# First attention of a four-stage block: scores from two 64-row halves of the array, and the last tile's output handed to the next stage

### What does this kernel compute?

```python
def _L0_xattn_ref(x, cond, Wq, bq, Wk, bk, Wv, bv, Wo, bo):
    HEADS, WINDOW = 8, 16          # C = 64 channels, hd = 8, T = 512
    q = einsum('oc,bct->bot', Wq, x) + bq
    k = einsum('oc,bct->bot', Wk, cond) + bk     # padded by 8 left, 7 right
    v = einsum('oc,bct->bot', Wv, cond) + bv     # padded likewise
    dots[b,h,t,w] = sum_d q[b,h,d,t] * k[b,h,d,t+w] * hd**-0.5
    attn = softmax(dots, axis=w)                 # 16 positions each
    out[b,h,d,t] = sum_w attn[b,h,t,w] * v[b,h,d,t+w]
    return einsum('oc,bct->bot', Wo, out) + bo
x = x + tanh(g_xattn[0]) * _L0_xattn_ref(layernorm(x), ctx_4096, ...)
x = x + tanh(g_ffn[0]) * _L0_ffn_ref(layernorm(x), ...)   # int4 rows, ternary weights
...
```

### What does the change do?

Scores: query copies now hold one of four channel groups each on all 128 partitions (masked by a per-partition scale), and only two masked copies of the keys are kept. A block of queries is two matmuls, one from rows 0 to 63 and one from rows 64 to 127, of 96 columns each, into two PSUM banks. Scores are issued for four blocks (two parts m) at once; the maximum, the subtraction and the exponential stay at one part each. The order of the output channels is rearranged to fit. The copies of keys fall from four to two for each tile.

Border: the loop runs two passes past the last tile. The last tile's weighing goes to the start of the first of them; its inversion, multiplication, projection by Wo, residual and row statistics are done in the first two passes of the first feed-forward. Ten instead of twelve tiles get their quantization factors before the feed-forward begins. The buffers handed over share memory with weights of the preparation and with later stages.

```diff
-            for h in range(Q4):
-                rows = slice(TB * h, TB * h + TB)
-                i = act.activation(a0.QD[rows, 0, :, h, :], pA[rows, :].rearrange("p (t c) -> p t c", t=NT),
-                                   ACT.Identity, bias=a0.bias[rows, 0:1])
+            for g in range(Q4):
+                i = act.activation(a0.QD[:, 0, :, g, :], pA[:, :].rearrange("p (t c) -> p t c", t=NT),
+                                   ACT.Identity, bias=a0.qb[:, g:g + 1], scale=a0.qmask[:, g:g + 1])
...
-            for r in range(R4):
-                i = act.activation(a0.KM[:, 0, r, LEFT:LEFT + D], pA[:, :], ACT.Identity, bias=a0.kb[:, r:r + 1], scale=a0.rmask[:, r:r + 1])
+            for v in range(2):
+                i = act.activation(a0.KM[:, 0, v, LEFT:LEFT + D], pA[:, :], ACT.Identity, bias=a0.kb[:, v:v + 1], scale=a0.kmask[:, v:v + 1])
...
+BANK = (0, 1, 2, 0, 2, 1, 0, 2)
...
-EARLY_Q, EARLY_N = N - 4, N - 1
+EARLY_Q, EARLY_N = N - 6, N - 1
...
             keep(self.win[rows, :], WIN - 1, [[-1, W0]], 1, NEG)
             keep(self.rmask[rows, :], 0, [[-HD0, R4]], 1, 0.0)
             keep(self.rmask[rows, :], HD0 - 1, [[HD0, R4]], -1, 0.0)
+            keep(self.qmask[rows, :], TB * (n % 2), [[-2 * HD0, Q4]], 1, 0.0)
+            keep(self.qmask[rows, :], 2 * HD0 - 1 - TB * (n % 2), [[2 * HD0, Q4]], -1, 0.0)
+        st.done(pool.tensor_tensor(self.kmask[:, :], self.rmask[:, 0:2], self.rmask[:, 2:4], ALU.add))
...
+class FirstAttentionOutput:
+
+
+    def __init__(self, nc, c):
+        sb = lambda n, s, dt=F32: c.enter_context(nc.sbuf_tensor("l0_" + n, s, dt))
+        sem = lambda n: c.enter_context(nc.semaphore("l0_" + n))
+        self.ternary = sb("ternary", [P, FJ * D], BF16)
+        words = self.ternary[:, :].bitcast(F32)
+        self.den, self.rec, self.yraw, self.yn = (words[:, n * D:n * D + D] for n in range(4))
+        self.wT, self.gbo = words[:, 4 * D:4 * D + P], words[:, 4 * D + P:4 * D + P + 1]
+        self.bias, self.cents, self.hotc = self.rec, self.yn[:, 0:D // 2], self.yn[:, D // 2:D]
+        self.cT, self.lnw = words[:, 4 * D + 2 * P:4 * D + 3 * P], words[:, 4 * D + 3 * P:4 * D + 3 * P + NCL]
+        self.rows = words[:, 4 * D + 3 * P + NCL:4 * D + 3 * P + NCL + 9 * N].rearrange("p (k n) -> p k n", k=9)
+        self.used, self.keep_c = words[:, FJ * D // 2 - 3 * NCL:FJ * D // 2 - NCL], words[:, FJ * D // 2 - NCL:]
+        self.inverted, self.normed, self.out_done, self.added, self.stat_ready = (
+            sem(n) for n in ("inverted", "normed", "out_done", "added", "stat_ready"))
...
-            def scores(it, a, m):
-                if m >= NBM:
-                    pe.wait_ge(exped, NM * it + m - NBM + 1)
-                elif not first(it, 1):
-                    pe.wait_ge(exped, NM * it - (NM - 1 - m) % NBM)
-                p = pM[m % NBM]
-                for i in range(2):
-                    t = 2 * m + i
-                    pe.matmul(p[:, i, :, :], QD[:, a, t, :, :].rearrange("p n t -> p (n t)"),
-                              KM[:, a, :, TB * t:TB * t + W0], start=(i == 0), stop=False, skip_group_check=True)
-                pe.matmul(p[:, :, :, :].rearrange("p i r c -> p (i r c)"), sh.identb[:, :],
-                          mask[:, :, :].rearrange("p a c -> p (a c)"), start=False, stop=False,
-                          skip_group_check=True).then_inc(scored, 1)
+            def scores(it, a, p):
+                if not (first(it, 1) and p == 0):
+                    pe.wait_ge(exped, NM * it + 2 * p - 1)
+                for i in range(R4):
+                    t = R4 * p + i
+                    for h in range(2):
+                        rows = slice(64 * h, 64 * h + 64)
+                        pe.matmul(pM[BANK[2 * p + h]][:, i, :, :], QD[rows, a, t, :, :].rearrange("p n t -> p (n t)"),
+                                  KM[rows, a, :, TB * t:TB * t + W0], start=(i == 0), stop=False, skip_group_check=True)
+                for h in range(2):
+                    pe.matmul(pM[BANK[2 * p + h]][:, :, :, :].rearrange("p i r c -> p (i r c)"), sh.identb[:, :],
+                              mask[:, :, :].rearrange("p a c -> p (a c)"), start=False, stop=False,
+                              skip_group_check=True).then_inc(scored, 1)
 
...
                 parts = {1: (0, 1), 2: (2, 3), 3: (4, 5), 4: (6, 7, 8), 5: (9, 10), 6: (11, 12), 7: (13, 14, 15, 16)}
+                if last(it - 1):
+                    for j in range(NJ):
+                        weigh(it - 1, s, j)
...
-                    if live(-1):
+                    if live(-1) and not last(it - 1):
                         for j in parts.get(m, ()):
                             weigh(it - 1, s, j)
                     if m == 7 and live(0):
                         lower(it, NM - 1)
-            over_tiles(pe, body, 0, 3)
+            over_tiles(pe, body, 0, 2)
 
...
-                dst = E[:, :, :].rearrange("p r (t c) -> p t r c", t=NT)[:, 2 * m:2 * m + 2, :, 0:W0]
-                act.activation(dst, pM[m % NBM][:, :, :, :], ACT.Exp, scale=HD0 ** -0.5).then_inc(exped, 1)
+                p, h = m // 2, m % 2
+                dst = E[:, :, :].rearrange("p r (t c) -> p t r c", t=NT)[:, R4 * p:R4 * p + R4, 2 * h:2 * h + 2, 0:W0]
+                act.activation(dst, pM[BANK[m]][:, :, :, :], ACT.Exp, scale=HD0 ** -0.5).then_inc(exped, 1)
 
...
                         for r in rs:
                             at = 64 * (r % 2) + TB
-                            i = act.activation(den[TB * r:TB * r + TB, :], pY[a][r // 2][at:at + TB, :], ACT.Copy)
+                            i = act.activation((o_in.den if last(t) else den)[TB * r:TB * r + TB, :], pY[a][r // 2][at:at + TB, :], ACT.Copy)
                         if rs[-1] == R4 - 1:
...
-                            rows = slice(TB * n, TB * n + TB)
-                            i = act.activation(QD[rows, s, :, n, :], pP[rows, :].rearrange("p (t c) -> p t c", t=NT),
-                                               ACT.Identity, bias=bias[rows, 0:1])
+                        for g in ns:
+                            i = act.activation(QD[:, s, :, g, :], pP[:, :].rearrange("p (t c) -> p t c", t=NT),
+                                               ACT.Identity, bias=qb[:, g:g + 1], scale=qmask[:, g:g + 1])
                         if ns[-1] == Q4 - 1:
                             i.then_inc(QD_ready, 1)
 
...
-                def copy_k(rs):
+                def copy_k(v):
                     if live(1):
-                        if rs[0] == 0:
+                        if v == 0:
                             act.wait_ge(k_done, it + 2)
-                        for r in rs:
-                            i = act.activation(KM[:, s, r, LEFT:LEFT + D], pP[:, :], ACT.Identity, bias=kb[:, r:r + 1], scale=rmask[:, r:r + 1])
-                        if rs[-1] == R4 - 1:
+                        i = act.activation(KM[:, s, v, LEFT:LEFT + D], pP[:, :], ACT.Identity, bias=kb[:, v:v + 1], scale=kmask[:, v:v + 1])
+                        if v == 1:
                             i.then_inc(KM_ready, 1)
...
                 if isinstance(it, int) and it == N:
                     qs.deviations(act, sh, 0, EARLY_Q, 0)
-                    qs.sums(act, sh, trash, 8, 9, 0)
-                if isinstance(it, int) and it == N + 1:
-                    qs.sums(act, sh, trash, 9, EARLY_Q, 0)
...
+                early_sums(4)
                 copy_y((2, 3))
                 if live(1):
                     act.wait_ge(v_done, it + 2)
                     if past(1, 1):
                         act.wait_ge(vT_ready, it + 1)
                     act.activation(v[:, LEFT:LEFT + D], pP[:, :], ACT.Identity, bias=bias[:, 2:3]).then_inc(v_copied, 1)
-            over_tiles(act, body, 0, 3)
+            over_tiles(act, body, 0, 2)
...
                         dve.wait_ge(out_done, t)
                     dve.tensor_tensor(yn[:, :], yraw[:, :], rec[:, :], ALU.mult).then_inc(normed, 1)
                 if isinstance(it, int) and it == N:
+                    dve.tensor_copy(o_in.wT, wT[:, 3, :])
+                    dve.tensor_copy(o_in.gbo, gbo[:, :])
                     qs.invert(dve, sh, 0, EARLY_Q, 0)
-                if isinstance(it, int) and it == N + 2:
...
-            over_tiles(dve, body, 0, 3, reach=2)
-
-
-def first_ffn(nc, io, sh, qs, norms, next_weights):
+            over_tiles(dve, body, 0, 2, reach=2)
...
                             pe.wait_ge(added, it - 2)
+                        else:
+                            pe.wait_ge(o_in.added, N)
                         for j in range(FJ):
...
                         transpose_x(it + 1, o)
+                    if ch == 1 and isinstance(it, int) and it == 1:
+                        pe.wait_ge(o_in.normed, N)
+                        pe.matmul(pD[:, :], o_in.wT, o_in.yn, start=True, stop=True).then_inc(o_in.out_done, 1)
                 if live(-1):
...
                         act.wait_ge(relu_done, n + 1)
```

(115 more changed lines are left out.)

11 lines of the change are left out of this document (3 added, 8 removed).

### What did one profiled run look like?

The page is one execution under the profiler, slowest core; times in us unless marked ns, Lnnn a source line. Parts: engine busy times, 40 slices in busy tenths (PEclk is TensorE's granted clock), DMA queues, the critical chain, the costliest instruction groups (busy, mean ns, idle before and its releaser), DMA issues. The chain is left out here.

```text
span 895.1 us, 17718 instructions
## 1 busy us (share of the span) xinstructions
PE 792.5 (89%) x6416; PEld 582.7 (65%) x6416; DVE 727.2 (81%) x1423; ACT 587.2 (66%) x1149; POOL 108.9 (12%) x121
## 2 busy tenths in 40 slices
PE   0458999999999997599999867999999999969997
PEld 0246777777777675355565546877878778748876
DVE  6957688788888878779999878998888889856678
ACT  1766787878787878497888735576676666754320
POOL 5013422342224222000000020000000000000000
PEclk9869999999999998699999979999999999987999
DMA  8800000000000000340000052000000000000004
GB/s 309 284 13 12 13 20 19 12 12 12 23 12 12 12 1 2 92 54 1 0 0 0 1 95 57 24 12 14 22 12 23 12 12 12 1 1 1 1 4 184
DMA packets 20176, 31.45 MB, mean 35 GB/s; under 512 B 5217, under 2 KB 6369, under 8 KB 20129
## 3 DMA queue, kind: packets, MB, share of 16 engines
q1 hardware_dynamic: 19632, 30.76, 11.8%
q10 hardware_dynamic: 336, 0.07, 0.0%
q0 software_dynamic: 160, 0.00, 0.0%
HBM read 26.63 MB, written 4.19 MB: 34 GB/s over the span
## 5 line engine op out<-in xcount | busy, mean ns | idle before, releaser
L793 DVE TENSOR_REDUCE a_nmax<-a_pM 128x8 fp32r<-128x384 f32 x128 | 69.4, 543 | 58.8 <-PE a_pM L609 58.6
L607 PE MATMUL a_pM<-a_KM,a_QD 128*128 128x192 f32 x512 | 115.2, 348 | 1.8 <-PEq L92 1.1
L594 POOL TENSOR_TENSOR a_VM<-a_vT,ones 32x544 f32<-32x544 f32 x64 | 87.1, 1361 | 191.2 <-PE a_pY L632 125.2
L632 PEld LDWEIGHTS a_pY<-a_ET,a_VM 128*64 128x64 f32 x2176 | 73.8, 140 | 49.3 <-issue 46.0
L607 PEld LDWEIGHTS a_pM<-a_KM,a_QD 128*128 128x128 f32 x512 | 83.1, 192 | 16.1 <-issue 9.5
L683 ACT ACTIVATE a_E<-a_pM 128x384 f32<-128x384 f32 x128 | 62.9, 492 | 40.3 <-PE a_pM L616 39.3
L632 PE MATMUL a_pY<-a_ET,a_VM 128*64 128x48 f32 (+2 forms) x2176 | 86.8, 227 | 2.2 <-ACT a_yraw L708 2.2
L801 DVE STREAM_TRANSPOSE a_ET<-a_E 128x1024 f32<-128x1024 f32 x64 | 78.2, 1222 | 1.2 <-ACT a_E L683 1.2
L1245 PE MATMUL a_pX<-a_xT,f0w 128*128 128x128 f32 x512 | 65.8, 284 | 0.8 <-DVE a_xT L1407 0.8
L1245 PEld LDWEIGHTS a_pX<-a_xT,f0w 128*128 128x128 f32 x512 | 62.8, 200 | 1.5 <-DVE a_xT L1407 1.2
L616 PE MATMUL a_pM<-a_nmax,a_identR 128*128 128x384 f32 x128 | 59.1, 462 | 3.3 <-DVE a_nmax L793 3.3
(11 more groups left out here) (326 smaller groups left out, 1750.1 us busy)
## 6 DMA issues: line engine op xcount, KB each, us to landing
a_ctx<-in_ctx SPq DMA_DIRECT2D x32, 256.0 KB
x<-in_x SPq DMA_DIRECT2D x4, 1024.0 KB, 9.6
out<-x SPq DMA_DIRECT2D x16, 256.0 KB, 2.0
w_raw_down<-in_L_ffn_w_down SPq DMA_DIRECT2D x4, 688.0 KB, 13.6
w_raw_gate<-in_L_ffn_w_gate SPq DMA_DIRECT2D x2, 1280.0 KB, 15.8
w_raw_up<-in_L_ffn_w_up SPq DMA_DIRECT2D x2, 1280.0 KB, 15.2
f0w<-in_L_ffn_codes SPq DMA_DIRECT2D x4, 512.0 KB, 9.2
a_wq_in<-in_L_xattn_Wq SPq DMA_DIRECT2D x1, 1024.0 KB, 5.5
```

Source lines behind the costliest of these rows:

```text
L594: pool.tensor_tensor(VM[rows, a, :, :, 0, n, :], vT[rows, :, :, :], ones, ALU.mult).then_inc(spread, 1)
L607: pe.matmul(p[:, i, :, :], QD[:, a, t, :, :].rearrange("p n t -> p (n t)"), KM[:, a, :, TB * t:TB * t + W0], start=(i == 0), stop=False, s ...
L632: mm = pe.matmul(pY[a][r // 2][rows, lo:hi], VM[:, a, j, r, :, :, :].rearrange("p e n d -> p (e n d)"), ET[:, r, at:at + hi - lo], start=( ...
L793: dve.tensor_reduce(nmax[:, m, :], pM[m % NBM][:, :, :, :].rearrange("p i r c -> p (i r) c"), AX.X, ALU.max, negate=True).then_inc(maxed, 1)
```

### How fast was the old version?

| | before |
|---|---|
| time, median of 3 runs | 894.55 us (893.3 to 896.3) |
| the profiled execution's own time | 896.9 us |
| its span | 895.1 us |
| PE busy in the span | 792.5 us (89%) |
| DVE busy | 727.2 us (81%) |
| ACT busy | 587.2 us (66%) |
| score matmuls (L607), busy | PE 115.2 us, x512 instructions |
| maxima of the scores (L793), busy | DVE 69.4 us |

### What was expected?

PE was taken to set the pace, busy 17.77 of 18.07 us in a steady tile. From 894.55 us, 29 us came off over some 15 tiles and net 4 at the border: about 861.5, predicted 862, 8 times in 10 between 846 and 884.

### Did it help?

Run time went up by 0.84%.

The changed kernel takes 903.06 us (median of 5 runs, 901.13 to 903.21) against 895.78 us before (5 runs, 893.3 to 897.72): a ratio of 1.0084, 95% interval 1.006 to 1.0107. It is slower, by 0.8%.

A forecast was written before the change was run, and what follows sets the result against it.

The forecast's parts named there:

- PE set the pace where the change acts: In one steady tile PE is busy 17.77 of 18.07 us, ahead of DVE at 14.96 and ACT at 14.49.
- the halves run side by side: In the scores, two array halves working at once would by columns alone need about 0.38 us instead of 0.75 per part.
- 0.25 us less for each part: Score instructions of one part: eight of 96 columns take 0.5 us, where four of 192 columns took 0.75 us.
- 2.0 us for each tile, from 18.07 to about 16.1: Steady tile: the score saving of 0.25 us for each part shortens the whole tile by 2.0 us.
- could also eat half of the gain: Paired scores wait for the exponential of the part two before; looser coupling of PE, DVE and ACT could halve the gain.
- 29 us shorter: Score loop: the saving for each tile, taken over some 15 steady tiles, comes to 29 us.
- DVE caps the gain: Steady tile: DVE's 14.96 us limits the gain to near 3 us for each tile, however fast PE gets.
- 7 us saved and 3 us back: Border: of 8.4 us no longer waited, 7 counted; DVE work in the feed-forward and ACT's denser last pass return 3.
- The strongest way to the other side: Scores: serial halves take 0.85 us, 0.1 more per part, about 13 over the stage; kernel near 903 us. Any slowdown over 0.3%: 0.12.

### Why was the prediction wrong?

The prediction was 862 us, faster, with a range of 846 to 884; the kernel took 903.06 us against 895.78 before.

The main cause: issuing the scores of two parts at once makes PE wait. Two halves that run side by side write two banks, and three banks serve all parts, so the second pair of a tile can't start before the exponential of part 0 has emptied one. On ACT that exponential stood behind two copies of the next tile's queries, and PE stood still for 1.24 us there in a steady tile. Over that tile PE's busy time fell by 0.97 us, but its idle time rose by 1.28 us, from 0.30 to 1.58: the tile went from 18.07 to 18.38 us. With the exponentials of the changed kernel moved ahead of the copies on ACT, and nothing else changed, PE was idle for 0.41 us of a tile, the tile took 17.46 us, and the kernel went from 903.06 to 892.15 us. The wait was thus worth about 11 us, more than the measured loss of 7.3 us.

Two more runs fit this. With the pairing alone, put on the kernel before with its full-height matmuls, the same wait appeared (1.28 us) and the time rose from 894.79 to 933.03 us; 0.96 us of each tile was there a second wait, for the key copies, which the changed kernel has at 0.29 us only, so the 38 us are not the price of the pairing in the changed kernel. With the handing over of the last tile alone the kernel took 897.42 us, a loss of 2.6 us. If the effects simply added up, the halves and the fewer key copies would have given back some 33 us; no run has them without the pairing, and none gives the pairs a fourth bank.

Point by point:

- That PE set the pace where the change acts was right: 17.77 of 18.07 us busy in a tile.
- That the halves run side by side was right: issued in turn, the 16 score instructions of a pair took 1.06 us, and one half after the other 1.59 us. The size was too large. The forecast was 0.25 us less for each part; with the mask it was 0.15 us (1.27 us for a pair, where two parts took 1.56).
- The Trainium skill's page "TensorEngine Tiling (Array Packing)", under Key Properties, says that different tiles of the array can load weights and multiply in parallel, and under Gotcha 1 that different row tiles write to different banks. The runs agree with the first (66 ns against 99 ns for an instruction); the second fits the two banks that the kernel gives them, and no run here tried a single bank.
- The step that failed is "2.0 us for each tile, from 18.07 to about 16.1". It was 2.3 us off in two ways. It put the new wait at nothing, as if PE were still fed without a gap: idle time rose by 1.28 us. And it sized PE's own saving at 2.0 us where the busy time fell by 0.97. The prediction's closing remark that the looser coupling "could also eat half of the gain" had the mechanism of the first, but it was neither followed through ACT's order of instructions nor given a term of the sum. The wait was worth more than all that PE saved.
- Even without the wait the forecast would have failed: 892.15 us lies above the range's upper end of 884. In that kernel PE's busy time is 0.72 us below the kernel before for each tile and the idle time 0.11 us above it, 0.61 us gained where 2.0 were forecast.
- The stage from the first score matmul to the last maximum of the scores, forecast 29 us shorter (15 tiles at 2.0 us would be 30), came out 7.0 us longer. Of these, 15 steady tiles at 0.31 us would be 4.7; the rest lies outside the steady tiles and was not followed up.
- That DVE caps the gain didn't come into play: it was busy 14.96 us of a tile both before and after.
- At the border the forecast was 7 us saved and 3 us back. Saved were 2.7 us, and 4.1 came back in the first feed-forward. The missing part: the last tile's whole weighing (6.2 us) now stands ahead of a projection by Wo on PE, and with it ahead of all that the last tile but one still needs before the feed-forward can begin; and it began only 5.3 us after the last maximum of the scores, as PE waited 4.25 us for a copy of sums on ACT. Counted from that maximum, the residual of the last tile but one came 15.3 us later in the kernel before (347.91 to 363.24) and 20.2 us later in the changed one (353.75 to 373.98).
- The strongest way to the other side, halves one after the other with about 903 us, gave nearly the measured time for a reason that did not occur; that the number agrees is luck. The score group's busy time shows it: 115.2 us before, 74.4 in the changed kernel, and 112.1 in the kernel that does issue the halves one after the other.

### What carries over to other kernels?

When a stage is set by one engine with a ring of buffers around it, cutting that engine's work is only half of the sum: ask for each new wait how many buffers now lie between it and what releases it, and what stands ahead of the releasing instruction in its own engine's queue. Issuing two units at once on a ring of three leaves one unit of slack where there were two, and any copy in front of the releasing instruction then lies on the path. And take what the engine saves over a whole period, with what stands around the instructions that were cut: here it was half of what was expected from the cut instructions alone. Before the kernel is built, the order on the engine that empties the buffers can be read from the timeline of the kernel before; after that, moving the releasing instruction ahead of the copies is a cheap trial.

### What did the runs show of the hardware?

- Half-height matmuls of 96 columns took 66 ns for an instruction when the two halves were issued in turn, and 99 ns in groups of eight of the same half. The gain from the order is a factor of 1.5 here, not 2.
- A query copy of 128x512 with a bias and a scale for each partition took 781 ns on ACT in the mean, where one of 32x512 with a bias alone took 679 ns. Two in a row took no longer for it: the exponential behind them started 1.34 us after the first in the changed kernel (193.43 to 194.77), and 1.39 us after it in the kernel before (189.73 to 191.12).
